# Two first products of a dense block, each on 64 rows of the TensorE array instead of 128

### What is the reference?

```python
def _L0_gnn_ref(nodes, row, col, edge_features, mW1, mb1, mW2, mb2, uW1, ub1, uW2, ub2):
    msg_in = jnp.concatenate([nodes[row], nodes[col], edge_features], axis=-1)
    messages = _mlp(msg_in, mW1, mb1, mW2, mb2)
    aggregated = jax.ops.segment_sum(messages, col, num_segments=nodes.shape[0])
    upd_in = jnp.concatenate([nodes, aggregated], axis=-1)
    return _mlp(upd_in, uW1, ub1, uW2, ub2)      # relu(upd_in @ uW1 + ub1) @ uW2 + ub2
...
x = _layernorm(x + _L0_gnn_ref(...))
x = _layernorm(x + _L1_gnn_ref(...))
x = _layernorm(x + _L2_gnn_ref(...))
x = _layernorm(x + _L3_gnn_ref(...))
```

### What does the change do?

Both products contract over the 64 partitions that hold weights, one over the upper, one over the lower half of the array; the zeros are no longer multiplied. The number of streamed columns (500), the two output banks and the semaphores stay as they are. The edge steps' use of the same weights is unchanged.

```diff
--- before.py
+++ after.py
@@ -704,8 +704,8 @@
                 yield
                 pe.wait_ge(d_ev[0], n + 1)
                 again(pe, d_us[0], 1, n)
-                pe.matmul(b0[:, 0:CE], w_upd_top[:, :], d_rowsT[0][:, :], start=True, stop=True)
-                pe.matmul(b1[:, 0:CE], w_upd_bot[:, :], d_rowsT[0][:, :], start=True, stop=True).then_inc(d_hm, 1)
+                pe.matmul(b0[:, 0:CE], w_upd_top[0:D, :], d_rowsT[0][0:D, :], start=True, stop=True)
+                pe.matmul(b1[:, 0:CE], w_upd_bot[D:D2, :], d_rowsT[0][D:D2, :], start=True, stop=True).then_inc(d_hm, 1)
                 yield
                 pe.wait_ge(d_relu, n + 1)
                 products(b0, D2, ((d_hid[0], w_out_a[:, :]), (d_hid[1], w_out_b[:, :]), (d_rowsT[0], center2[:, :])), d_mm[0])
```

### What did one profiled run look like?

One profiled execution on the slowest core, in us unless ns is written; L12 is line 12 of the kernel. 1 busy time (PEld: TensorE's weight loads), 2 busy tenths in 40 slices (PEclk: granted clock), 3 DMA queues, 4 the chain that ended last, 5 costly groups with the idle time before them and its releaser, 6 DMA issues.

```text
span 2765.9 us, 40450 instructions
## 1 busy us (share of the span) xinstructions
PE 2003.2 (72%) x11409; PEld 1536.8 (56%) x11409; DVE 1790.1 (65%) x3473; ACT 1067.8 (39%) x2227; POOL 1598.0 (58%) x1641
## 2 busy tenths in 40 slices
PE   1788888888787888876777776667776656666665
PEld 0566656656566777765656656666666543333332
DVE  3355555555546887888888888888888843333433
ACT  0344444444444444444444444444444421111211
POOL 4777777777774566544444433333333347777776
PEclk9899999999988888899999998888888766666766
DMA  3344433333331111135555543333333322322322
GB/s 97 57 66 68 74 69 73 66 75 68 73 67 34 38 39 37 38 84 139 143 136 139 142 113 100 97 91 96 94 92 100 103 79 65 76 74 69 83 69 51
DMA packets 300378, 226.34 MB, mean 82 GB/s; under 512 B 80008, under 2 KB 258141, under 8 KB 300253
## 3 DMA queue, kind: packets, MB, share of 16 engines
q1 hardware_dynamic: 249136, 187.64, 26.2%
q0 software_dynamic: 51200, 38.27, 7.9%
HBM read 155.83 MB, written 74.66 MB: 83 GB/s over the span
## 4 chain that ended last, share of the span: by engine, by line
POOL 33%; PE 25%; issue 18%; DVE 14%; ACT 8%; DMA 1%; SPq 1%; DVEq 1%; POOLq 0%; ACTq 0%
PE bank L695 14%; POOL e_rows L604 14%; POOL slot_table L608 7%; POOL out_dram L608 6%; POOL e_src L604 5%; PE bank L686 3%; DVE d_x L989 3%; DVE d_u L998 2%; ACT d_hid L847 2%; ACT d_sq L828 2%; DVE e_agg L1065 2%; ACT e_sq L828 2%; PE bank L735 1%; PE bank L707 1%; PE bank L769 1%
## 5 line engine op out<-in xcount | busy, mean ns | idle before, releaser
L604 POOL DMA_INDIRECT e_src<-edge_rows,source_all x600 | 584.4, 974 | 714.3 <-PE bank L769 472.0
L604 POOL DMA_INDIRECT e_rows<-in_x_dram,index_all x400 | 391.8, 979 | 154.4 <-issue 121.6
L828 ACT ACTIVATE d_sq<-d_u 125x512 f32<-125x512 f32 x400 | 247.5, 628 | 491.5 <-DVE d_u L998 365.0
L769 PE MATMUL bank<-ident,e_src 125*64 125x125 f32 (+1 forms) x600 | 124.0, 365 | 251.0 <-DMA e_src<-edge_rows,source_all 158.2
L604 POOL DMA_INDIRECT e_slot<-slot_table,index_all x200 | 205.7, 1029 | 161.6 <-DVE slot_all L1150 106.0
L998 DVE TENSOR_TENSOR d_u<-bank,bias 125x512 f32<-125x512 f32 x300 | 199.1, 680 | 143.2 <-PE bank L695 141.9
L989 DVE TENSOR_TENSOR d_x<-d_u,d_inv 125x512 f32<-125x512 f32 x400 | 277.3, 693 | 13.7
L983 DVE TENSOR_REDUCE d_var<-d_sq 125x8 f32<-125x512 f32 x400 | 258.1, 674 | 5.4 <-DMA out_dram<-d_x 3.4
L1065 DVE TENSOR_TENSOR_SCAN e_agg<-e_mask,e_agg,bank 64x500 f32<-64x500 f32 (+1 forms) x150 | 187.2, 1248 | 97.3 <-PE bank L815 81.4
L608 POOL DMA_INDIRECT slot_table<-edge_all,index_all x200 | 208.2, 1041 | 60.9 <-issue 60.9
L608 POOL DMA_INDIRECT out_dram<-e_new,index_all x200 | 197.8, 989 | 71.7 <-issue 60.3
(11 more groups left out here) (179 smaller groups left out, 4740.0 us busy)
## 6 DMA issues: line engine op xcount, KB each, us to landing
e_mask<-same_row SPq DMA_DIRECT2D x150, 250.0 KB, 3.6
edge_rows<-e_new SPq DMA_DIRECT2D x150, 224.0 KB
e_rows<-edge_rows SPq DMA_DIRECT2D x150, 224.0 KB
d_rows<-in_x_dram SPq DMA_DIRECT2D x100, 224.0 KB
out_dram<-d_x SPq DMA_DIRECT2D x100, 224.0 KB
e_mask<-forget_row SPq DMA_DIRECT2D x50, 250.0 KB, 3.7
e_src<-edge_rows,source_all POOLq DMA_INDIRECT x600
e_rows<-in_x_dram,index_all POOLq DMA_INDIRECT x400, 2.5
```

The source lines that it names most:

```text
L604: pool.indirect_dma_start(out=o, out_offset=None, in_=table, in_offset=bass.IndirectOffsetOnAxis(ap=idx_col, axis=0)).then_inc(s, 16)
L769: last = pe.transpose(b1[0:width, q * P:(q + 1) * P], e_src[c][:, q, 0:width], ident[0:P, 0:P])
L828: act.activation(o_sq, u, ACT.Square).then_inc(squared, 1)
```

### How fast was the old version?

| what | value |
|---|---|
| median of three runs | 2775.04 us (2773.03 to 2779.35) |
| the profiled execution | 2767.59 us, span 2765.9 us |
| TensorE matmul busy | 2003.2 us (72%) |
| VectorE busy | 1790.1 us (65%) |
| GpSimd busy | 1598.0 us (58%) |
| ScalarE busy | 1067.8 us (39%) |
| mean granted TensorE clock | 0.847 of full speed |

### What did the forecast say?

The prediction took GpSimd to bound the first edge layer, alternating TensorE and VectorE the counting stage, and mostly ScalarE and VectorE the second layer. Gains of 8 us (counting) and 5 us (third layer) gave 13 us: 2762 us, range 2742 to 2780.

### What happened to the run time?

New time over old: 1.011, so slower.

The kernel became 1.1% slower: 2807.31 us (median of three runs, 2801.70 to 2809.80) against 2775.04 us, a ratio of 1.011 with a 95% interval of 1.0079 to 1.014. The profiled execution took 2809.80 us, its span 2808.1 us; that of before was quicker than its three timed runs and that of after the slowest of its three, so the two traces stand 42 us apart where the medians stand 32 us apart.

The account below looks back on a forecast made before the run.

Parts of the forecast that it names:

- the sum: Whole kernel: 8 us from the counting stage plus 5 us from the third edge layer, 13 us faster in all.
- The overlap: Each dense block's pair: only the second top pass runs beside the first bottom pass, 0.42 us less per block.
- a switch of shape: From the second product to the one-row products: changing array shape takes 0.93 us where 0.84 would do, 0.09 more.
- VectorE could follow: Counting stage: VectorE can keep up with the earlier products, as it waits 0.72 us for them.
- The first layer gains nothing: First edge layer: GpSimd's gathers and scatters, 51.5% and 26.6%, form the chain, so 26 blocks gain nothing.
- The third layer's term: Third edge layer: the pair is on the chain; 0.42 us off half of some 24 blocks gives 5 us.
- The way to the other side: Some 45 chain blocks: no overlap, draining switches and an exposed weight load add 12 us, 2787 us; chance of slower 0.12.

### Why was the prediction wrong?

**The main cause.** The prediction was 2762 us, 13 us faster; the kernel took 2807.31 us, 32 us slower. With half of the pair's work (the products with zeros) gone, TensorE's granted clock fell from a mean of 0.847 to 0.813, and products that stand on the chain of waits ran at 1.2 GHz more often. Two runs show that it is this, more than the shape of 64 rows. With one of the two full products taken out and no 64-row product in the program, the kernel took 2804.98 us at 0.816; with the 64-row pair done twice, 2780.52 us at 0.852. In the second edge layer the five numbers line up: 398.0 us before, 413.7 changed, 413.7 with one full product, 398.6 with the pair twice, 414.9 with both products on the same rows.

Of the 42 us between the two traces the second edge layer has 15.7, the first 10.7, the counting stage 9.9 and the third layer 4.9. In the second layer and the counting stage the slow steps carry the loss, and on their chain of waits stand the 24 output products of a dense block (line 695) with 4.16 to 5.50 us instead of 2.90. The first layer's part comes through GpSimd, and how much of it is the clock's is open.

**The step that failed first: the sum had no term for the clock.** The prediction named a clock that had fallen, 1.42 us for a product that otherwise takes 0.84, and took it as given. It priced TensorE's time at the clock of before, though it meant to change what TensorE does between its waits. In the second edge layer, from which it took nothing, the 24 output products on the chain took 4.57 us in a slow step against 2.90, and the layer lost 15.7 us, the largest loss of any stage.

**The overlap was mis-sized, and too small.** The prediction had one pass run beside another, 0.42 us less per block, and 0.09 us against it for a switch of shape. Both passes run beside their counterparts, each pair of starts within 0.01 us, and the distance from the pair's start to the next products fell from 1.77 to 1.03 us. The switch of shape costs little here: with two 64-row products that can't overlap the same distance is 1.87 us, 0.10 more than with full ones. The Trainium skill says in "TensorEngine Tiling (Array Packing)", under "Key Properties", that different tiles can run weight loads and products in parallel, and that a change of the tiling mode drains the engine. The equal starts agree with the first; the 0.10 us is all that the second, with whatever else the shape costs, adds at the full clock here.

**In the counting stage a second path was nearly as long.** The prediction read that both products stood on the chain of the counting stage with about 5% each, took 0.33 us off each of 25 blocks there, 8 us, and checked that VectorE could follow. It didn't look at ScalarE. The hidden activation stands behind ScalarE's squares for the third and fourth layer, which wait for VectorE, which is held by two scans, 2.52 us together. That path was nearly as long: with TensorE 0.74 us earlier, a step at the undisturbed pattern went from 13.8 to 13.7 us, and TensorE waited 0.72 us for the activation. With one full product taken out the step was 13.7 us too. At best the stage had 23 times 0.1 us to gain, not 8 us. Instead, 9 of its 23 steps after the change take 15.0 us or more (one before), with the output products at the lower clock, and with the change in this stage alone it took 324.5 us instead of 318.9.

**"The first layer gains nothing" was right as far as it went; it lost.** GpSimd sets the pace there, so no gain could show. But GpSimd's gathers and scatters themselves grew from 600.0 to 611.5 us, as VectorE's two running sums came to lie on a gather or scatter in most steps (1.85 us for a gather that takes 0.94; 18 of 600 lasted over 1.6 us, one before). With the change in that layer alone the layer took 764.3 us instead of 755.0 and the kernel 2782.87 where 2773.47 was measured beside it without the change. Whether the shorter pair or the lower clock (0.92 to 0.89 in this layer) moves the sums onto the gathers isn't told apart by these runs. It need not all be the clock's: with the pair done twice, at 0.93, the layer still took 759.7 us, with no instruction of GpSimd that long.

**The third layer's term was right in kind.** The prediction took 0.42 us off the pair in half of the third layer's blocks. There the pair is on the chain, and one that begins at the lower clock shrank from 2.27 to 1.75 us, near the 0.42 us predicted. It bought nothing: the stage's clock fell from 0.84 to 0.79 and its length was 528.1 us against 523.2, which is within its spread: in two kernels that leave this layer as it was, it took 527.2 and 527.9.

**The way to the other side was named wrongly.** The prediction's way to a slower kernel was halves that don't overlap and drains at each switch. The halves did overlap. Two 64-row products that can't, both on the upper rows, did make a much slower kernel, 2911.05 us, but at most 0.10 us a block of it is the switch at full clock; most of the loss came where the clock was 0.81 and 0.69, in the counting stage (355.0 us) and the third layer (599.9 us).

What stays open is what of TensorE's work the gate goes by. Busy time in the records isn't enough: with both products on the upper rows the pair took as long as before the change (1.87 us against 1.77) and TensorE was busy for 347.7 of 450 us of the third layer against 316.7, and it got the lower clock, 0.69 against 0.84. Part of the longer busy time follows from the lower clock, and these are sums over a stretch; how the busy time lay within it was not compared. The Trainium skill's page "TensorE: Matmul & The Clock Gate" says in Part 1 that the gate is set by how busy the engine has been, and that throttling is the default which activity releases. The runs agree as to the direction where work was taken out or put back; read as the busy time that a profile shows, the run with both products on the upper rows doesn't fit it.

### What carries over to other kernels?

Before taking work from TensorE, look at the granted clock of the stage: where it already moves between its two levels, less work can make every other product dearer, and the sum needs a term for it. A cheap test is to put the work back as repeats: here the kernel with the pair done twice took 2780.52 us, with the pair done once 2807.31. And before counting time on the chain as gained, find the second-longest path into the same wait, on each engine that feeds it; a path shorter by only 0.1 us leaves only that.

### What did the runs show of the hardware that was not expected?

Two float32 products on the upper and the lower 64 rows run their passes in pairs: upper and lower first pass both at 988.20 us, the second ones at 988.72 and 988.73.

The clock can fall though TensorE has products of the same number and length: with both on the same 64 rows, four passes in 1.87 us where four of 128 rows took 1.77, the third layer ran at 0.69 instead of 0.84.

A GpSimd gather that takes 0.94 us took up to 1.90 us when two VectorE scans ran back to back beside it; 18 of the 600 gathers and scatters of the layer took over 1.6 us.
